# A third buffer for the weighted powers of a graph attention stage

## The diff under test

`weighted` gets three buffers in place of two, `weigh` and the cast index it modulo 3, and `weigh(m)` waits for the readers of tile m - 3. The helper `columns` takes its modulus from the tile's own shape. The other two tiles keep two buffers.

```diff
+        WEIGHTED = 3
...
-        weighted = sbuf("p1_weighted", [P, LEAD, HEADS, CHUNK])
+        weighted = sbuf("p1_weighted", [P, WEIGHTED, HEADS, CHUNK])
...
         def columns(tile, m):
-            return tile[:, m % LEAD].rearrange("p h r -> p (h r)")
+            return tile[:, m % tile.shape[1]].rearrange("p h r -> p (h r)")
...
-                nc.scalar.copy(weighted_high[:, m % LEAD], weighted[:, m % LEAD]).then_inc(high_ready, 1)
+                nc.scalar.copy(weighted_high[:, m % LEAD], weighted[:, m % WEIGHTED]).then_inc(high_ready, 1)
...
-                if m >= LEAD:
-                    dve.wait_ge(high_ready, m - LEAD + 1)
-                    dve.wait_ge(pool_low_ready, m - LEAD + 1)
-                    dve.wait_ge(low_ready, m - LEAD + 1)
+                if m >= WEIGHTED:
+                    dve.wait_ge(high_ready, m - WEIGHTED + 1)
+                    dve.wait_ge(pool_low_ready, m - WEIGHTED + 1)
+                    dve.wait_ge(low_ready, m - WEIGHTED + 1)
                 dve.wait_ge(looked, m + 1)
-                nc.vector.tensor_tensor(weighted[:, m % LEAD], ps_look[:],
+                nc.vector.tensor_tensor(weighted[:, m % WEIGHTED], ps_look[:],
                                         adj_t[:, i % ADJ, k].unsqueeze(1).broadcast_to([P, HEADS, CHUNK]),
                                         ALU.mult).then_inc(weighed, 1)
```

## What the kernel has to compute

```python
def _gat_head(h, node_adj, edge_adj, W, a):
    hW = h @ W
    hp = (node_adj > 0).astype(hW.dtype) @ hW
    hm = (node_adj < 0).astype(hW.dtype) @ hW
    e_plus = jax.nn.leaky_relu(jnp.concatenate([hp, hm], axis=1) @ a, ALPHA)[:, 0]
    e_minus = jax.nn.leaky_relu(jnp.concatenate([hm, hp], axis=1) @ a, ALPHA)[:, 0]
    att = jnp.where(edge_adj > 0, e_plus[None, :], NEG_INF)
    att = jnp.where(edge_adj < 0, e_minus[None, :], att)
    att = jax.nn.softmax(att, axis=1)
    return att * edge_adj @ hW
...
edge_support = _gat_head(heads 0, 1, 2 summed) / HEADS
```

## Baseline

| | |
|---|---|
| Time, median of 3 | 1527.92 us |
| Profiled execution: its own time | 1533.01 us |
| Profiled execution: span | 1531.2 us |
| Mean granted TensorE clock | 0.966 |
| PE busy | 1357.2 us (89%) |
| DVE busy | 1293.6 us (84%) |
| ACT busy | 1106.5 us (72%) |
| POOL busy | 512.7 us (33%) |
| DVE busy between 750 and 950 us (attention) | 185.70 of 200 us |
| PE busy in the same stretch | 193.76 of 200 us |

### Its profile

How to read it: one execution, slowest core, us unless ns; L and a number is a source line. 1 busy time by engine, 2 the same in 40 slices (tenths; PEclk the granted TensorE clock), 3 DMA queues, 4 the chain that set the end, 5 groups by cost and what they waited for, 6 DMA issues and landing times. The chain is left out here.

```text
span 1531.2 us, 19203 instructions
## 1 busy us (share of the span) xinstructions
PE 1357.2 (89%) x6272; PEld 932.4 (61%) x6272; DVE 1293.6 (84%) x1235; ACT 1106.5 (72%) x1058; POOL 512.7 (33%) x340
## 2 busy tenths in 40 slices
PE   6999999638999999999999999999997586699997
PEld 5655555325666666666666666666664464477785
DVE  4888888647999999999999999999996389978896
ACT  5988999357887887787878878777664364657673
POOL 0000000013546546546555455455554043010100
PEclk9999999859999999999999999999999798899999
DMA  8877777383555555555545555553231623589993
GB/s 294 277 268 278 264 277 267 96 318 109 167 167 163 172 166 168 169 165 161 171 158 173 168 165 168 165 166 117 83 90 50 192 93 128 192 316 335 344 361 151
DMA packets 71892, 295.93 MB, mean 193 GB/s; under 512 B 8813, under 2 KB 14445, under 8 KB 53917
## 3 DMA queue, kind: packets, MB, share of 16 engines
q1 hardware_dynamic: 68108, 288.41, 55.7%
q10 hardware_dynamic: 3696, 6.46, 1.2%
HBM read 288.38 MB, written 6.46 MB: 193 GB/s over the span
## 5 line engine op out<-in xcount | busy, mean ns | idle before, releaser
L692 POOL TENSOR_TENSOR p_weighted_low<-p_weighted,p_weighted_high 128x640 fp32r<-128x640 f32 x256 | 405.3, 1583 | 385.4 <-ACT p_weighted_high L798 385.4
L798 ACT CAST p_weighted_high<-p_weighted 128x1536 fp32r<-128x1536 f32 x256 | 378.7, 1479 | 178.2 <-DVE p_weighted L970 171.1
L970 DVE TENSOR_TENSOR p_weighted<-p_ps_look,p_adj_t 128x1536 f32<-128x1536 f32 x256 | 449.6, 1756 | 59.3 <-DVE p_weighted_low L978 39.9
L978 DVE TENSOR_TENSOR p_weighted_low<-p_weighted,p_weighted_high 128x896 fp32r<-128x896 f32 x256 | 307.0, 1199 | 0.4 <-ACT p_weighted_high L798 0.4
L1142 PE MATMUL p_ps_gathered<-p_weighted_high,x_high 128*128 128x512 f32 x768 | 243.4, 418 | 0.1
L1142 PE MATMUL p_ps_gathered<-p_weighted_low,x_high 128*128 128x512 f32 x768 | 227.1, 397 | 0.6 <-POOL p_weighted_low L692 0.5
L1142 PE MATMUL p_ps_gathered<-p_weighted_high,x_low 128*128 128x512 f32 x768 | 227.0, 397 | 0.0
L322 DVE TENSOR_TENSOR p_low<-p_adj_t,p_high 128x2048 fp32r<-128x2048 f32 x64 | 146.4, 2287 | 33.7 <-PE p_ps_masks L405 29.1
L1142 PEld LDWEIGHTS p_ps_gathered<-p_weighted_high,x_high 128*128 128x128 f32 x768 | 134.1, 188 | 61.6 <-issue 32.3
L1585 DVE TENSOR_TENSOR p_low<-p_adj_t,p_high 128x2048 fp32r<-128x2048 f32 x64 | 144.8, 2289 | 29.9 <-ACT p_high L1554 29.8
L1142 PEld LDWEIGHTS p_ps_gathered<-p_weighted_low,x_high 128*128 128x128 f32 x768 | 144.7, 189 | 38.4 <-DVE p_weighted_low L978 1.9
(11 more groups left out here) (147 smaller groups left out, 1812.2 us busy)
## 6 DMA issues: line engine op xcount, KB each, us to landing
p_adj_t<-in_adj_c SPq DMA_DIRECT2D x138, 1024.0 KB, 5.5
p_stage<-in_adj SPq DMA_DIRECT2D x128, 512.0 KB, 3.8
p_adj_t<-in_adj_c SPq DMA_DIRECT2D x108, 512.0 KB, 3.5
p_diag<-in_diag_row ACTq DMA_DIRECT2D x8, 256.0 KB, 4.1
p_x_cols<-in_x_cols SPq DMA_DIRECT2D x1, 2048.0 KB, 7.9
neighbour_sums<-p_sums ACTq DMA_DIRECT2D x8, 256.0 KB, 3.8
edge_support<-p_support_t ACTq DMA_DIRECT2D x8, 256.0 KB, 2.3
p_inputs<-neighbour_sums SPq DMA_DIRECT2D x8, 256.0 KB, 2.9
```

Of the source, the lines that this page charges most:

```text
L692: nc.gpsimd.tensor_tensor(columns(weighted_low, m)[:, 0:POOL_COLUMNS], columns(weighted, m)[:, 0:POOL_COLUMNS], columns(weighted_high, m)[ ...
L798: nc.scalar.copy(weighted_high[:, m % LEAD], weighted[:, m % LEAD]).then_inc(high_ready, 1)
L970: nc.vector.tensor_tensor(weighted[:, m % LEAD], ps_look[:], adj_t[:, i % ADJ, k].unsqueeze(1).broadcast_to([P, HEADS, CHUNK]), ALU.mult). ...
L978: nc.vector.tensor_tensor(columns(weighted_low, m)[:, POOL_COLUMNS:], columns(weighted, m)[:, POOL_COLUMNS:], columns(weighted_high, m)[:, ...
```

## Forecast, written ahead of the run

VectorE was taken to bound the attention stage, with product and low parts in turn. Waits of 39.9 + 4.5 = about 44 us saved, less 16 us paid back, gave 28 us: 1527.9 - 28 = 1500 us, range 1485 to 1516 us.

## Timing with the edit

The kernel now needs 1.4% less time.

The changed kernel takes 1508.28 us, the median of four runs (1506.56 to 1509.35), beside 1529.39 us for the kernel before (four runs). The ratio is 0.9856, with a 95% interval of 0.9834 to 0.9877: 21 us, or 1.4%, faster. The granted TensorE clock between 750 and 950 us of the span was 1.00 in both kernels.

What follows compares the result with a forecast made beforehand.

Steps and rivals of the forecast that it cites:

- about 44 us at most: Attention stage, ahead of VectorE's product: waits of 39.9 and 4.5 us both go with three buffers, no work added.
- The first term: Ahead of VectorE's product: the wait for its own low parts just issued, 0.23 us each, 39.9 us over 256 tiles, goes.
- The second term: Ahead of VectorE's product: waits for the ScalarE cast, 4.5 us, go with three buffers.
- roughly half of the overlap is paid: VectorE's low parts lengthen by half their added overlap with GpSimd's subtraction: 0.06 us per tile, 16 us over 256.
- The strongest way to the other side: Longer subtractions pay back the whole gap, late look-ups lose 0.04 us per tile: about 1538 us; slower by over 0.3%: 0.03.
- TensorE is not the limit there: Attention stage: VectorE sets the pace, as TensorE's look-ups wait 111.0 us for the product.

## Review

### Why the prediction was right, and where it was short

It forecast 1500 us in a range of 1485 to 1516 us; measured were 1508.28 us. The direction and the mechanism hold; the gain and what comes back of it were both taken too small, and these errors largely cancel.

Per tile, VectorE runs a product (the looked-up powers times the tile of adj, 1.756 us) and its low parts (a subtraction, 1.199 us), while GpSimd subtracts the other columns.

**The main cause of the gain: the product's wait for VectorE's own last instruction.** With two buffers 211 of the 256 products came right behind low parts on VectorE, and had to wait for that instruction to finish. The change makes the product wait for older ones. With the third buffer kept and this one wait put back, the kernel took 1529.95 us, 1.0001 times the kernel before (0.9981 to 1.0022): the wait carries the whole 21 us, and the buffer without it gains nothing that can be measured.

**The gain was forecast as 39.9 us of waits for the own low parts and 4.5 us of waits for the cast, "about 44 us at most".** The start of a product less the end of the low parts ahead of it, summed over the 211 tiles where one follows the other, shrank by 48.4 us. The first term was too small because this joint does not stop at zero: it went from a gap of 0.20 or 0.23 us to an overlap of 0.07 us, about 0.30 us where the idle time of the profile shows 0.22 us. The second term was a misreading: 3.8 of the 4.5 us stand at products that start 0.10 to 0.18 us behind the end of their look-up, and 5.5 us stood under the cast's name, too, when the own wait alone was put back and the cast waited for was that of the tile three back. The forecast took the wait for the look-up as unchanged; with the misnamed part it was 18.8 us before and is 20.2 us after.

**The payback was forecast as "roughly half of the overlap is paid", 16 us; it was 30.4 us.** The direction was right: with the product earlier, VectorE's low parts run further into GpSimd's subtraction, and they went from 1.199 to 1.318 us each. The rate was taken from two instructions, one with 0.04 us of overlap and one with 0.27 us, which cannot tell half of it from an offset. The traces show an offset: 0.11 us left on GpSimd cost nothing, 0.57 us cost 0.44, 0.67 us cost 0.55, so the first 0.13 us are free and every further one is paid in full. This rule gives the duration of all 512 low parts in the two kernels to 0.02 us.

**That 1500 us came near is in part luck.** With the right rate and the right joint, an estimate from the kernel before has larger terms and the same difference. The 182 products that the profile shows waiting for the own low parts would each start 0.30 us sooner, 55 us; the low parts grow by as much as the tiles follow sooner in the end, so half of the 0.30 us, 27 us in all, comes back; 28 us would be left, as forecast. Measured were 48.4 us less 30.4 us, and some 2.5 us of smaller gains on VectorE: 20.5 us in the attention stage. The trace shows where part of the difference lies: 77 of the 211 products now start 0.10 to 0.18 us behind their look-up, against 25 before, so the look-up ends the wait where the low parts no longer do. Against a joint that nothing else holds up (-0.08 us after, 0.22 us before) these products lose an estimated 23 us after and 9 us before.

**That the growth is the overlap was tested.** With GpSimd's subtraction cut from 1.588 to 1.033 us, so that the kernel leaves out 256 columns of the low parts, and nothing changed on VectorE, the low parts of the changed kernel fell from 337.4 to 288.9 us. The Trainium skill, "SBUF — State Buffer", section "SBUF: two separate sides", says that a VectorE instruction with two SBUF inputs and a GpSimd one that reads SBUF exclude each other for the whole instruction, whichever starts first. The traces agree, but for the 0.13 us that cost nothing: the low parts have two SBUF inputs and wait for the rest of GpSimd's instruction, while the product, which reads one input from PSUM, had a mean of 1.748 to 1.756 us in every kernel.

**The strongest way to the other side came in part only.** It was that the whole gap is paid back by longer low parts and that look-ups come late on top. The payback was 30.4 us of 48.4 us, and the wait for the look-up as a whole grew by 1.4 us. The two are not independent: when GpSimd's work was shortened in both kernels, the third buffer was worth only 13.4 us in place of 21.1 us, as the wait for the look-up took 51.4 us in place of 24.3 us. The step "TensorE is not the limit there", read from 111.0 us that its look-ups wait for the product, held, but this slack was 75.0 us with the third buffer: TensorE's look-up stands close behind GpSimd as the next limit, and part of the 30.4 us would have been lost there anyway. How much of the 48.4 us would be kept with neither was not tried.

### What to carry to other kernels

A wait on an engine's own last instruction is a gap in every turn of the loop, though it looks harmless: one more buffer turns it into a wait for something long done. Here that moved the product forward by about 0.3 us at each such place, 48.4 us in all, of which 30.4 us were paid back. Before counting that as gained, ask what the earlier start will run into: take the rate of a collision from several instructions with long and short overlap, not from two, and look at the next wait behind it, here a look-up in order behind a tile of matmuls.

### What the runs showed of the hardware

- VectorE waits for GpSimd inside its own instruction: the time shows as longer busy time (up to 2.13 us for a subtraction that takes 1.08 us alone), not as idle time, so a rising busy share (DVE 84 to 87% here) is not more work done. The wait is the rest of GpSimd's instruction less 0.13 us, to 0.02 us in all 512 low parts of the two kernels. GpSimd waits likewise: a subtraction that began 0.37 us ahead of the end of VectorE's low parts took 1.82 us in place of 1.57 us.
- Two VectorE instructions with no wait between them overlap by 0.07 us in the records, so that idle time summed from a profile understates what a removed wait gives (0.22 us of idle time at such a joint, 0.30 us gained there). One that waits for the result of the one before starts 0.20 or 0.23 us behind its end. The Trainium skill, "VectorE: DVE Perf Modes", section "The DRAIN you can't avoid", reports that a semaphore after each of eight copies cost nothing; here the wait on the instruction before cost about 0.30 us at the joint, and the measurement decides.
- The releaser that a profile names can be the wrong one of several: 3.8 of 4.5 us put down to a ScalarE cast stood at products that started 0.10 to 0.18 us behind the end of a TensorE look-up, while the cast that they had to wait for had ended long before (in one of them 3.24 us before the product started).
